# Attention of the first four query tiles moved into the last units of the expert mixing

## The edit

The helpers of the attention (`scores`, `pv`, `group_max`, `tile_factors`, `probs`, `transpose_probs`) move ahead of the mixing's functions and take the engine as an argument. For the first four tiles they are called in the mixing's units 84 to 90 (of 93), with probability and output buffers of their own. After the mixing, VectorE forms the four weighted tiles one after the other, TensorE transposes each in two halves of eight 128x128 blocks into PSUM, and ScalarE copies each half to `waoT_0`. The first loads of the stored residual on GpSimd no longer wait for the third weighted tile. The output stage starts at T = 1.

```diff
+        probT0 = at("probT0", [128, 10, 128], BF16, off=ar0_off + 53248)
+        prob0_3 = at("prob0_3", [128, 512], BF16)
+        prob0 = at("prob0", [128, 768], BF16, off=hi_off + 31744)
...
+        with nc.psum_tensor("pPadV", [128, 2560], F32), \
+                nc.psum_tensor("pV0", [128, 4, 128], F32) as pV0, \
+                nc.psum_tensor("pTW0", [128, 8, 128], BF16) as pTW0, \
+                nc.psum_tensor("pTW1", [128, 8, 128], BF16) as pTW1:
...
+        S0, V0 = 84, 87
...
+        def scores(e, i, g):
+            x, w = gidx[i, g], width(i, g)
+            dst = pS[:, x % 2 if x >= 4 else 0, :]
+            if x == 0:
+                e.wait_ge(s_t3v, 16)
+            elif x <= 5:
+                e.wait_ge(s_exp, min(x, 4))
...
@@ sp_mix
+                if S0 + 6 <= x < S0 + 10:
+                    transpose_probs(e, x - S0 - 6, 0)
             load_oproj(12)
+            e.wait_ge(s_pv, 4)
             load_oproj(13)
@@ pe_mix
+                if S0 <= w < S0 + 4:
+                    scores(e, w - S0, 0)
+                if V0 <= w < V0 + 4:
+                    pv(e, w - V0, 0)
@@ ac_mix
+                if S0 <= w < S0 + 4:
+                    probs(e, w - S0, 0)
@@ ve_mix
+                if S0 <= w < S0 + 4:
+                    group_max(e, w - S0, 0)
+                if S0 < w <= S0 + 4:
+                    tile_factors(e, w - S0 - 1)
@@ po_out
-            e.wait_ge(s_wa, 3)
@@ pe_out
+            for q in range(8):
+                i, hf = q // 2, q % 2
+                e.wait_ge(s_wa, i + 1)
+                if q >= 2:
+                    e.wait_ge(s_t3v, 16 + q - 1)
+                for b in range(8):
+                    mm = e.transpose(pTW[q % 2][:, b, :],
+                                     wao[:, i % 2, 8 * hf + b, :],
+                                     identb[:])
+                mm.then_inc(s_t3, 1)
...
+                        e.wait_ge(s_t3v, 24)
@@ ve_out
+            for i in range(4):
+                combine(i)
@@ ac_out
+            for q in range(8):
+                u, hf = q // 2, q % 2
+                e.wait_ge(s_t3, 16 + q + 1)
+                e.activation(waoT_0[:, 8 * hf:8 * hf + 8,
+                                    u * 128:(u + 1) * 128],
+                             pTW[q % 2][:], AF.Copy).then_inc(s_t3v, 1)
```

More of the change, by code:

```diff
@@ L225, in build_program @@
         assert top[0] <= mid_off + 16384
+        probT0 = at("probT0", [128, 10, 128], BF16, off=ar0_off + 53248)
+        prob0_3 = at("prob0_3", [128, 512], BF16)
+        prob0 = at("prob0", [128, 768], BF16, off=hi_off + 31744)
+        assert top[0] <= vtm_off
         waoT_1 = at("waoT_1", [128, E, 512], BF16, off=hi_off)
@@ L302, in build_program @@
             pass
+        with nc.psum_tensor("pPadV", [128, 2560], F32), \
+                nc.psum_tensor("pV0", [128, 4, 128], F32) as pV0, \
+                nc.psum_tensor("pTW0", [128, 8, 128], BF16) as pTW0, \
+                nc.psum_tensor("pTW1", [128, 8, 128], BF16) as pTW1:
+            pass
+        pTW = [pTW0, pTW1]
         with nc.psum_tensor("pPadS", [128, 3584], F32), \
@@ L1935, in plain_mix @@
                 wstage[:], axis=AX.X).then_inc(s_pr, 1)
+        s_mx = sem("group_max")
+        s_nm = sem("group_shift_ready")
+        s_sc = sem("score_group")
+        s_exp = sem("group_probs")
+        s_pt = [sem(f"probs_transposed{i}") for i in range(8)]
+        s_pv = sem("pv_of_group")
+        s_tf = sem("tile_factor_step")
+        s_fs = sem("tile_shift")
+        s_be = sem("tile_group_scales")
+        s_cb = sem("ao_combined")
+        s_wa = sem("wao_tile")
+        s_wt = s_w0
@@ new lines, in build_program @@
+        wt0 = 32
+        s_o2 = sem("out_block")
+        s_vq = sem("out_block_added")
+        s_sq2 = sem("out_block_squared")
+        s_ss = sem("out_sumsq")
+        s_rs = sem("out_rstd_step")
+        s_vz = sem("ln2_step")
+        s_zst = s_yst + [sem(f"z_stored{i}") for i in range(5, 10)]
+        z0 = [32 * ((36 - i) // 5) if i < 5 else 0 for i in range(10)]
+        s_yr = s_wp + s_sl
+        y0 = [160] * 4 + [256] * 4
+        s_qa = sem("squares_added")
+        s_oq = sem("f32_ones_ready")
@@ new lines, in build_program, with opr, a2p, a2n @@
+        SLOTS = 16
+        def opr(h):
+            return (opr_0[:, h, :] if h < 8 else opr_1[:, h - 8, :]
+                    if h < 14 else opr_2[:, h - 14, :])
+        NR = 11
+        def a2p(m):
+            r = m % NR
+            return (a2[:, 2 * r:2 * r + 2, :] if r < 8 else
+                    a2t[:, 2 * r - 16:2 * r - 14, :] if r < 10 else a2x[:])
+        def a2n(n):
+            r, b = n // 2 % NR, n % 2
+            return (a2[:, 2 * r + b, :] if r < 8 else
+                    a2t[:, 2 * r - 16 + b, :] if r < 10 else a2x[:, b, :])
@@ new lines, in asq, with waoT, n_groups @@
+        def asq(n):
+            return asq_1[:, 0, :] if n % 3 == 2 else asq_0[:, n % 3, :]
+        def waoT(c):
+            return waoT_1 if c % 2 else waoT_0
+        def n_groups(i):
+            return i // 8 + 1
+        groups = [(i, g) for i in range(NT) for g in range(n_groups(i))]
+        gidx = {ig: x for x, ig in enumerate(groups)}
+        g0 = [gidx[i, 0] for i in range(NT)] + [len(groups)]
+        tf0 = [0]
+        for i in range(NT):
+            tf0.append(tf0[-1] + (1 if n_groups(i) == 1 else 4))
@@ new lines, in width, with groups_of, s_slot, v_slot @@
+        def width(i, g):
+            return min(1024, 128 * (i + 1) - 1024 * g)
+        def groups_of(T):
+            return groups[g0[4 * T]:g0[4 * T + 4]] if 0 < T < 8 else []
+        def s_slot(T, j):
+            n = len(groups_of(T))
+            return j * 8 // n
+        def v_slot(T, j):
+            return s_slot(T, j) + 3
+        def s_at(T, k):
+            return [x for j, x in enumerate(groups_of(T))
+                    if s_slot(T, j) == k]
+        def v_at(T, k):
+            return [x for j, x in enumerate(groups_of(T))
+                    if v_slot(T, j) == k]
@@ new lines, in done_at, with spread, probT, prob_of @@
+        def done_at(T, k):
+            return [i for i, g in v_at(T, k) if g == n_groups(i) - 1]
+        def spread(n):
+            return [(j + 1) * 16 // (n + 1) for j in range(n)]
+        def probT(x):
+            return probT_1[:, 0] if x % 8 == 7 else probT_0[:, x % 8]
+        norm_at = [2, 4, 6, 8, 10, 12, 13, 14]
+        load_at = {5: 3, 7: 4, 9: 5, 11: 6, 13: 7}
+        load_at0 = {1: 2, 3: 3, 5: 4, 7: 5, 9: 6, 11: 7}
+        S0, V0 = 84, 87
+        def prob_of(x, w):
+            if x >= 4:
+                return prob[:, x % 4, 0:w]
+            if x == 3:
+                return prob0_3[:, 0:w]
+            return prob0[:, 64 * x * (x + 1):64 * x * (x + 1) + w]
@@ new lines, in probT_of, with transpose_probs @@
+        def probT_of(x, w):
+            if x >= 4:
+                return probT(x)[:, 0:w // 128, :]
+            b = x * (x + 1) // 2
+            return probT0[:, b:b + w // 128, :]
+        def transpose_probs(e, i, g):
+            x, w = gidx[i, g], width(i, g)
+            e.wait_ge(s_exp, x + 1)
+            if x >= 8:
+                e.wait_ge(s_pv, x - 7)
+            e.dma_start(probT_of(x, w), prob_of(x, w),
+                        transpose=True).then_inc(s_pt[x % 8], 16)
+        def scores(e, i, g):
+            x, w = gidx[i, g], width(i, g)
+            dst = pS[:, x % 2 if x >= 4 else 0, :]
[3 more added lines that the diff above has]
+                e.wait_ge(s_exp, min(x, 4))
+            else:
+                e.wait_ge(s_exp, x - 1)
+            if x == 5:
+                e.wait_ge(s_tile, 96)
+            diag = g == n_groups(i) - 1
+            for a in range(0, w, 512):
+                b = min(w, a + 512)
+                mm = e.matmul(dst[:, a:b],
+                              qfm[:, i * 128:(i + 1) * 128],
+                              kfm[:, 1024 * g + a:1024 * g + b],
+                              start=True, stop=not (diag and b == w))
+            if diag:
+                mm = e.matmul(dst[:, w - 128:w], identb[:], causal[:],
+                              start=False, stop=True)
+            mm.then_inc(s_sc, 1)
@@ new lines, in pv @@
+        def pv(e, i, g):
+            x, w = gidx[i, g], width(i, g)
+            e.wait_ge(s_pt[x % 8], 16 * (x // 8 + 1))
+            if x == 0:
+                e.wait_ge(s_tile, 68)
+            elif x in (4, 5):
+                e.wait_ge(s_t3v, 24)
+            elif g == 0 and i >= 6:
+                e.wait_ge(s_cb, g0[i - 1])
+            if g == 0 and i % 4 == 1 and i // 4 >= 2:
+                e.wait_ge(s_rs, 2 * (i // 4 - 2) + 1)
+            for b in range(w // 128):
+                mm = e.matmul(pAO[i % 2][:, g, :] if x >= 4
+                              else pV0[:, i, :], probT_of(x, w)[:, b, :],
+                              vtm[:, 8 * g + b, :], start=(b == 0),
+                              stop=(b == w // 128 - 1))
```

(148 more changed lines are left out.)

## The computation

```python
def mix(proj):
    pe = jnp.einsum('nc,ech->neh', x, proj)
    return jnp.einsum('ne,neh->nh', w, pe)
q, k, v = (mix(q_proj), mix(k_proj), mix(v_proj))
scores = jnp.einsum('bqh,bkh->bqk', q, k) * scale      # causal mask
attn = jax.nn.softmax(scores, axis=-1)
ao = jnp.einsum('bqk,bkh->bqh', attn, v).reshape(B * T, H)
wa = jnp.einsum('ne,nh->enh', w, ao)
out = jnp.einsum('enh,ehc->nc', wa, o_proj)
```

## Baseline

| what | before |
|---|---|
| time, median of 3 runs | 4046.63 us (4039.33 to 4737.83) |
| profiled execution, its own time | 4048.39 us |
| span in the trace, slowest core | 4045.6 us (8 cores: 4029.3 to 4045.6) |
| TensorE busy | 3875.4 us, 96% |
| VectorE / ScalarE / GpSimd busy | 2687.9 / 1975.1 / 809.7 us |
| granted TensorE clock, mean | 0.985 on that core |
| first matmul of the output projection | at 3471.35 us |

### One profiled run, no edit

How to read it: one execution, slowest core, us unless ns; L and a number is a source line. 1 busy time by engine, 2 the same in 40 slices (tenths; PEclk the granted TensorE clock), 3 DMA queues, 4 the chain that set the end, 5 groups by cost and what they waited for, 6 DMA issues and landing times.

```text
span 4045.6 us, 69337 instructions; the slowest of 8 cores (4029.3 to 4045.6 us)
## 1 busy us (share of the span) xinstructions
PE 3875.4 (96%) x22061; PEld 2120.1 (52%) x22454; DVE 2687.9 (66%) x3573; ACT 1975.1 (49%) x3659; POOL 809.7 (20%) x623
## 2 busy tenths in 40 slices
PE   6999999999999999999999899999999999799988
PEld 2444444458888888844444344444444444344443
DVE  3344655547777776635655688978896989477774
ACT  2222222236777766722222277777777777132431
POOL 1000201300000000000000443334333433233223
PEclk8999999999999999999999999999999999899999
DMA  9466754344443525576757735353535343567775
GB/s 221 89 141 146 142 171 98 96 124 110 122 128 108 142 102 130 141 174 202 207 179 218 165 84 126 92 128 84 126 93 125 84 114 116 124 169 193 180 172 179
DMA packets 515363, 560.53 MB, mean 139 GB/s; under 512 B 152643, under 2 KB 425668, under 8 KB 505028
## 3 DMA queue, kind: packets, MB, share of 16 engines
q1 hardware_dynamic: 390388, 364.69, 30.7%
q0 software_dynamic: 109648, 128.47, 19.0%
q10 hardware_dynamic: 14976, 62.92, 4.4%
HBM read 474.23 MB, written 125.83 MB: 148 GB/s over the span
## 4 chain that ended last, share of the span: by engine, by line
PE 86%; DMA 5%; DVE 4%; issue 3%; ACT 1%; POOL 1%; SPq 1%; DVEq 0%; ACTq 0%; POOLq 0%
PE pW L1637 10%; PE pO L2436 9%; PE pXa L1958 7%; PE pXb L1958 7%; PE pQY L1031 6%; PE pFa L637 5%; PE pFb L637 5%; PE pQXb L1031 4%; PE pQXa L1031 4%; PE pQXc L1031 4%; PE pYa L1958 4%; PE pZ L1958 3%; PE pYb L1958 3%; PE pQZ L1031 3%; PE pGa L637 2%
## 5 line engine op out<-in xcount | busy, mean ns | idle before, releaser
L2436 PE MATMUL pO<-waoT,opr 128*128 128x512 bf16 x1995 | 474.5, 385 | 37.1 <-DMA waoT<-wao 16.6
L2035 ACT ACTIVATE wst<-pXa,wrt 128x128 bf16<-128x128 f32 x564 | 373.2, 1034 | 173.4 <-PE pXa L1958 173.4
L1637 PE MATMUL pW<-ou,wop 128*128 128x512 bf16 x1996 | 446.7, 379 | 3.1 <-issue 0.5
L2035 ACT ACTIVATE wst<-pXb,wrt 128x128 bf16<-128x128 f32 x552 | 365.6, 1034 | 135.1 <-PE pXb L1958 135.1
L1468 POOL TENSOR_TENSOR ysum<-ybf 128x1024 bf16<-128x1024 bf16 x93 | 201.8, 2170 | 677.4 <-PE pXa L1958 348.0
L2436 PEld LDWEIGHTS pO<-waoT,opr 128*128 128x128 bf16 x2048 | 196.9, 99 | 265.7 <-issue 57.4
L1637 PEld LDWEIGHTS pW<-ou,wop 128*128 128x128 bf16 x2048 | 197.1, 98 | 260.8 <-issue 30.0
L1662 ACT ACTIVATE asq<-abuf 128x512 bf16<-128x512 f32 x128 | 80.5, 629 | 371.8 <-DVE abuf L1736 366.1
L1463 POOL TENSOR_TENSOR ysum<-ybf 128x1024 bf16<-128x1024 bf16 x93 | 215.2, 2314 | 35.4 <-DMA ybf<-ybf_s 25.4
L2088 DVE TENSOR_REDUCE accf<-wst 128x128 f32<-128x2048 bf16 x96 | 193.9, 2019 | 27.1 <-DVE wst L2082 27.1
L2343 POOL TENSOR_TENSOR psum_q<-psum_q,asq 128x512 f32<-128x512 f32 x112 | 135.1, 1206 | 340.9 <-ACT asq L2591 336.0
(11 more groups left out here) (316 smaller groups left out, 8188.0 us busy)
## 6 DMA issues: line engine op xcount, KB each, us to landing
ybf<-ybf_s SPq DMA_DIRECT2D x96, 1024.0 KB, 6.3
xb<-xbf_s SPq DMA_DIRECT2D x46, 2048.0 KB, 8.1
xs<-x_fm SPq DMA_DIRECT2D x128, 256.0 KB, 5.8
y_s<-abuf SPq DMA_DIRECT2D x56, 512.0 KB, 9.3
a<-y_s POOLq DMA_DIRECT2D x48, 512.0 KB, 4.7
z_fm<-a ACTq DMA_DIRECT2D x48, 512.0 KB, 3.8
xbf_s<-xb SPq DMA_DIRECT2D x8, 2048.0 KB, 7.7
opst<-oprojh ACTq DMA_DIRECT2D x16, 1024.0 KB, 7.9
```

The source lines that it names most:

```text
L1637: mm = e.matmul(pW[:, n % 4, :], wop[:, k // 2, j, k % 2 * 128:k % 2 * 128 + 128], ou[c % 2][:, j, :], start=(j == 0), stop=(j == NCH - 1))
L2035: op = e.activation(dst[:, :, s0 + i], by_expert(src[:])[:, :, i], AF.Copy, scale=wrt[:, g, c + i:c + i + 1])
L2436: mm = e.matmul(pO2[:, n % 2, :], opr(ei)[:, k * 128:(k + 1) * 128], waoT(c)[:, ei, :], start=(ei == 0), stop=(ei == E - 1))
```

## On the chip

About level: a run takes 0.35% less time than it did.

| what | before | after |
|---|---|---|
| ratio of times, after to before | | 0.9965, 95% interval 0.9954 to 0.9976 |
| median of 10 runs each | 4129.79 us | 4032.19 us |
| fastest run | 4039.33 us | 4024.25 us |
| span in the trace, slowest core | 4045.6 us | 4027.3 us |

Both medians hold runs in which the cores of one die had a lower clock; the ratio leaves those out, and it is the number to go by. It puts the gain at 0.35% of some 4044 us: 14 us, between 10 and 19. That is inside the predicted range, and faster, but more than the 8 us of the forecast sum.

What follows compares the result with a forecast made beforehand. TensorE was taken to set the end until the mixing stops, then a handover in which it idles. 10.4 - 1.3 - 1.0 = 8 us gained, 0.2%; predicted 4037 us, range 4027 to 4047.

Steps and rivals of the forecast that it cites:

- shorter handover: Between the last value tile and the output projection: 15.2 us left (11.4 VectorE products, 3.8 transposes and copies), 10.4 us less.
- added work: In the mixing: scores, mask and weighted values, 24 pieces of 0.054 us, add 1.3 us on a full engine.
- stalls: In the mixing: with a single score tile, tiles 1 to 3 wait for the exponential before, about 1 us in all.
- estimates of 1.11 and 1.3: Behind the fourth weighted product: each ScalarE copy of 1024 columns about 1.11 us, eight TensorE transposes about 1.3 us.
- the projection still starts at the low clock, as before, so nothing is won there: Start of the output projection: TensorE's clock is low as before the change, so no gain there.
- VectorE had room: In the mixing: VectorE takes on 4.2 us over five units and has 4.4 us idle there, so it just fits.
- The way to the other side: In the remaining mixing units: VectorE falls behind, TensorE waits for sums and drained banks; some 15 us of delay, 4052 us.
- The last line of the forecast: Whole kernel: 4037 us, range 4027 to 4047; chance 0.98 of staying within 2%.

## Afterwards

### Why the direction was right and the size was not

The forecast was 8 us faster, as a sum of 10.4 us from a shorter handover, 1.3 us of added work and 1.0 us of stalls. Measured were 14 us (ratio 0.9965, 0.9954 to 0.9976).

**The main cause: the time between the last value tile of the mixing and the first matmul of the projection, in which TensorE waits, fell from 26.0 to 14.8 us.** The direction and most of the size came from this, and the forecast named it. Before, the first four tiles went through scores, softmax, two DMA transposes and the weighting behind the last value tile. After, only the weighted products (11.4 us on VectorE) and 3.4 us of transposes and copies are left. Two parts share the gain nearly without overlap. With TensorE transposing the weighted tiles, and the attention left behind the mixing, that time (the handover) was 19.8 us, 6.2 less than before; with the early attention, the residual loads early as in the change, and the transposes left to DMA, it was 20.1 us, 5.9 less; with both it is 11.2 less. That a transpose by DMA is costly here has a reason which the forecast did not name: the weighted tiles' transposes take 4.3 us when nothing else moves, and 7.0 to 10.9 us while residual loads run (before, the last also runs beside the third). Starting the loads earlier and nothing else does not help: the handover was 27.0 us, as the first transpose of the probabilities then took 6.7 us in place of 2.3. The transposes on TensorE and the copies on ScalarE stay out of that contention.

One such transpose is enough to fill the DMA engines. The busy tenths of the 16 engines between 3452.9 and 3457.0 us before the change, with the first weighted tile's transpose and nothing else moving for most of it:

```profile
DMA  0000000000399999999999999999999999610000
```

And the queues between 3455 and 3471 us (packets, MB, share of the 16 engines; q1 is the sync engine's, q0 GpSimd's), with transposes and three loads:

```profile
q1 hardware_dynamic: 7889, 1.99, 67.7%
q0 software_dynamic: 432, 1.57, 29.1%
```

The Trainium skill, in "DMA: Bandwidth & Descriptors", section "SWDGE vs HWDGE vs iDMA", has DMAs issued by GpSimd and by the sync engine served by the same 16 engines; the trace agrees, as the transposes' queue and the loads' queue add up to 97% of those engines' time there.

**The step that the handover would be 15.2 us** held: it is 14.8 us. The copies took 1.02 us each and the eight transposes 1.03, against estimates of 1.11 and 1.3. The gain was put 0.8 us too low: one half of it is these 0.4 us, the other that the one core that was read had 25.6 us before and the median core 26.0.

**A step that failed: "the projection still starts at the low clock, as before, so nothing is won there".** It starts at the low clock, but not for as long. Before, on core 2, the granted clock was 0.50 for 3 us and reached 1.00 only in the course of the next 4; after, it is 0.54 for 3 us and then 1.00. The add of the first piece comes 5.6 us behind the first matmul (5.2 to 5.8 on single cores) in place of 6.7 (5.8 to 7.4): 1.1 us won. With 21 further matmuls put ahead of the projection the clock was at 1.00 from its start on seven of eight cores, and that add came at 4.5 us; with DMA transposes and next to nothing for TensorE to do in the last 20 us it came at 6.4. So it is TensorE's work ahead of the projection that brought the gain. Which part of it did is not shown: behind the 64 transposes stand 0.85 us of the next block's scores, which end 0.7 us ahead of the projection, and no run parts the two. Nor is the amount of work all of it: with the same transposes and scores but the attention left behind the mixing the add came at 4.8 us, with 4.7 to 7.1 on single cores, and why it came sooner there stays open. The Trainium skill, in "TensorE: Matmul & The Clock Gate", section "What's actually happening", says that the throttled clock is the default and that activity releases it; these runs agree.

**The step that added about 1 us of stalls failed too.** None show: with the added attention TensorE is busy 100.00 of 100 us on core 2. The work itself had been put at 1.3 us, and the eight units of the mixing that hold it grew by 1.1 us in all. The forecast read from the program that each exponential, issued after ScalarE's last copies of a unit, would end behind the start of the next unit. In the trace the exponential is through in time: on core 0 the first one starts at 3331.44 us and is done with its sum at 3332.13, and the next scores start at 3332.79.

```profile
3331.44 0.63 ACT L2150 ACTIVATE prob<-pS,negm 128x128 bf16<-128x128 f32 x1
3331.92 0.21 ACT L2150 ACTIVATION_READ_ACCUMULATOR prob<-pS,negm 128x1 f32 x1
...
3332.79 0.27 PE L2078 MATMUL pS<-kfm,qfm 128*128 128x256 bf16 x1
```

**VectorE had room, as forecast.** The way to the other side, in which it falls behind in the last units and TensorE waits, did not come: in the window from 3300 to 3400 us of core 2 it is busy 92.48 us after and 92.69 before, and TensorE 100.00. The forecast took the 92.69 for work and found that the added 4.2 us just fit. Part of it was, by all signs, waiting. The same addition takes VectorE 0.29 us in one half of a unit and 1.87 us in the other, where it ends right behind an addition of GpSimd that it ran beside (core 3 before):

```profile
3341.25 0.29 DVE L2099 TENSOR_TENSOR vtm<-accf,acc 128x128 bf16<-128x128 f32 x1
3345.44 1.87 DVE L2099 TENSOR_TENSOR vtm<-accf,acc 128x128 bf16<-128x128 f32 x1
3345.03 2.13 POOL L1468 TENSOR_TENSOR ysum<-ybf 128x1024 bf16<-128x1024 bf16 x1 [7.82 <-PE pXb L1958]
```

Over eight units of that core the 16 additions of this kind took 17.7 us before and 15.5 after, so the new steps came in part out of such waits. That GpSimd causes the waits is read from the times alone.

**What no step spoke of.** The tail behind the last add is 0.8 us shorter, which is taken up below. The terms seen make 12.0 us of the 14: the forecast's 8.1, 0.8 more of handover, 1.1 of clock, 1.2 of added work and stalls that did not come, and 0.8 of tail. The last line of the forecast, 4037 us, is not its sum either: 4046.63 less 8 is 4038.6. Between the first and last add, the projection took 548.8 us in the trace of the kernel before and 546.9 after, but 546.6 in a kernel that differs from the one before by a single dropped wait, and single cores before have between 545.4 and 550.1. I take these 1.9 us for scatter of one execution and not for an effect of the change.

### What to carry to other kernels

At a handover between two stages, list what stands behind the last result of the first stage, and move out of it all that does not depend on that result; here the early attention cost 1.1 us inside a full stage and took 5.9 us out of the gap. Ask of every DMA on that short chain what else uses the DMA engines just then: a small transpose that takes 4.3 us alone took about twice that beside loads, and moving the loads only moved the loss. And read the clock of the stage that starts after a gap, since what the engine does in the gap decides how long that stage begins at half speed.

### What the runs showed that I had not expected

- A DMA transpose of 128x2048 numbers from one place of the core's memory to another takes 4.3 us alone and 7.0 to 10.9 us beside loads of 512 KB; beside a small transpose of probabilities it took 6.0. One of 128x128 takes 2.3 us alone and 6.7 us beside the loads.
- During the 64 transposes by TensorE in the changed kernel the clock stayed at its lower level, 0.52 on average over the 15 us up to the projection (core 2):

```profile
3442.00:3457.00 15.00, 8.10 (x67) 6.87 (x67) 11.16 (x10) 7.70 (x8) 1.86 (x4) 0.52 0.36 136
```

- With 21 plain matmuls added in the same stretch it rose before the projection (0.91 between 3441 and 3445 us in that run).
- The tail is 16.9 us in all three kernels that transpose the first four tiles by TensorE, and 17.6 to 18.1 us in all three that do it by DMA. The computing in it is not what differs: from the last add to the issue of the last store it is even 0.3 us longer in the first three (12.5 us against 12.2). But that store lands 3.8 to 4.3 us after its issue in the first three and 4.1 to 6.0 us in the others, and what is left behind its landing is 0.6 us against 0.9 to 1.0. Why transposes some 570 us earlier should matter to that store was not tried, and stays open.
